# Weights behind the down product: two ScalarE relus and one VectorE subtraction in place of relu, product, copy and subtraction

## The chip, the cores and the metric

One Trainium2 chip, 8 cores, one batch element of the graph network per core. The cores do not talk to each other; each runs the same program on its own 1024 tokens. The metric is the device time of the slowest core in microseconds (us). A core has TensorE (PE, matrix products into PSUM), ScalarE (ACT), VectorE (DVE), GpSimd (POOL) and SyncE (SP), which here only issues transfers. PEld is TensorE's weight load.

## The reference, cut to what matters

```python
def _L0_ffn_ref(x, Wg, bg, bias, W1, b1, W2, b2):        # D=128, 8 experts of 256, top 2
    gate_logits = x_flat @ Wg + bg + bias
    topk_vals, topk_idx = jax.lax.top_k(gate_logits, TOP_K)
    topk_w = jax.nn.softmax(topk_vals, axis=-1)
    combine = (one_hot(topk_idx, NUM_EXPERTS) * topk_w[..., None]).sum(axis=1)
    h = jax.nn.relu(jnp.einsum('td,edh->teh', x_flat, W1) + b1)
    y = jnp.einsum('teh,ehd->ted', h, W2) + b2
    out = jnp.einsum('ted,te->td', y, combine)
x = x + gnn(layernorm(x), adj)      # attention over 1024 nodes, 4 heads, masked by adj
x = x + ffn(layernorm(x))           # all 8 experts are computed for every token
```

The order of arithmetic in question is the last but one: a token's hidden vector h of an expert may be multiplied by its routing weight before the down product, or the product y after it; the sum over the experts is the same. Since every product with w1 and w2 keeps float32 accuracy from float32r operands, each operand is held as an upper part (the value as TensorE takes it) and a lower part (the value less its upper part), and three products are added: upper x upper, lower weight x upper, upper weight x lower.

## The kernel before, in words

Tokens lie in two halves ("query blocks", c = 0 and 1) of QC = 512 columns. The attention runs through 16 steps (two halves by 8 key blocks); behind it stand, for each half, the output projection, a residual with normalisation (statistics, `centre`, `norm2`), a second normalisation (`stats3`, `norm3`), the turn of the normed tokens (`turn_x2`), the gate product (`gates`), twelve small VectorE steps that choose two experts and their weights (`choose`), and the turn of the weights (`turn_comb`). For half 0 this is done in the attention's last steps; for half 1 it is threaded between the first experts of half 0.

The expert stage has 16 rounds n (8 experts of half 0, then 8 of half 1). Per round TensorE runs `up(n)` (six matmuls of 128x512 into one of two pairs of PSUM banks, `scores`), and `down(n)` (six matmuls). Between them, for each of two 128-row parts k of the hidden layer: ScalarE writes relu(up + b1) to `relu` (L782), VectorE multiplies by the routing weight into `weighted` (L1070), ScalarE copies that to the upper part `hid_hi` (L790), and GpSimd (L425) or VectorE (L1078, for one k of round 3 and of rounds 6 to 15) subtracts to the lower part `hid_lo`. All downs of a half add into one bank, `pden`, onto the turned residual and the b2 term (L622, L625), and ScalarE copies it out (L796) in two halves of 256 columns.

The weights of experts 0 and 1 are spread over the 128 partitions by TensorE (`pick` times `combT`, L611, into `pctx`); those of experts 2 to 7 go to DRAM and come back as one broadcast transfer each (`spread`, SP's queue).

Nothing plans the order at run time. Each engine works through its own list, in the order in which the code issues it, and waits on semaphores; a waiting instruction holds up everything behind it on its engine. The order of each list is written out by hand, by tests such as `if n == 4` in the loops over the rounds. On TensorE `up(n+1)` comes just before `down(n-2)`.

## Time and profile before

| | us |
|---|---|
| median of 3 runs | 172.24 (172.03 to 173.64) |
| the profiled execution, slowest core | 172.17 |
| its span on core 4, first to last instruction | 170.3 |
| spans of the other cores | 164.6 to 169.3 |
| busy: PE / DVE / ACT / POOL | 138.4 / 124.7 / 105.0 / 81.5 |

The span leaves out 1.9 us around the first and the last instruction. The cores reach the expert stage at different times (their inputs arrive at different times), and then take about equally long for it; core 4 is the slowest. The busy time of PE counts matmuls that overlap, so two matmuls issued 0.23 us apart show as 0.39 us each. The busy shares are averages over the attention, where VectorE and ScalarE are the fuller ones, and the expert stage from about 103 us on.

### The profile page before, as it was taken

The numbers are of one execution on the slowest core, as the hardware profiler recorded it, in microseconds if no ns is written. First come the engines' busy times: TensorE is split into PE (matmuls) and PEld (weight loads), VectorE is DVE, ScalarE is ACT, GpSimd is POOL, SyncE is SP. The second block draws the span as 40 slices with busy tenths as digits, with TensorE's granted clock in tenths as the row PEclk, the third lists the DMA queues.
The fourth block names the chain that finished last, engine by engine and source line by source line (L and its number), as shares of the span: only waits on it lengthen the run. The fifth ranks groups of instructions, "written<-read, shape, count | busy, mean of one in ns | idle before, by whom it ended". The sixth has DMA issues, their size and how long they took to land. (4 is left out here: it accounts for less than half of the span.)

```text
span 170.3 us, 2089 instructions; the slowest of 8 cores (164.6 to 170.3 us)
## 1 busy us (share of the span) xinstructions
PE 138.4 (81%) x646; PEld 75.2 (44%) x646; DVE 124.7 (73%) x212; ACT 105.0 (62%) x171; POOL 81.5 (48%) x83
## 2 busy tenths in 40 slices
PE   6439968499977999757956879799199999999992
PEld 6425625122222222312211226578078776778760
DVE  0257796399998885965455639599977985899991
ACT  3123635678859788337727695583664878768751
POOL 7101999000599435150199423266539535244670
PEclk9965999969999999996597899999855999999999
DMA  4699973969600000000000000039200008500001
GB/s 114 131 297 340 331 257 123 243 188 212 220 5 2 4 0 0 0 2 0 0 0 4 0 0 0 5 35 259 80 2 0 0 4 235 195 5 0 0 0 62
DMA packets 6554, 14.28 MB, mean 84 GB/s; under 512 B 752, under 2 KB 1408, under 8 KB 6416
## 3 DMA queue, kind: packets, MB, share of 16 engines
q1 hardware_dynamic: 6256, 13.68, 27.4%
q10 hardware_dynamic: 288, 0.48, 1.5%
q8 instruction: 5, 0.08, 0.3%
q14 instruction: 5, 0.04, 0.1%
HBM read 12.55 MB, written 1.61 MB: 83 GB/s over the span
## 5 line engine op out<-in xcount | busy, mean ns | idle before, releaser
L696 ACT ACTIVATE probs<-clipped 128x1024 f32<-128x1024 f32 x32 | 33.7, 1054 | 26.4 <-DVE clipped L877 26.3
L425 POOL TENSOR_TENSOR hid_lo<-weighted,hid_hi 128x512 fp32r<-128x512 f32 x21 | 29.4, 1413 | 25.3 <-ACT hid_hi L790 25.3
L877 DVE SCALAR_TENSOR_TENSOR clipped<-scores,adj 128x1024 f32<-128x1024 f32 x32 | 38.1, 1214 | 0.3 <-PE scores L480 0.3
L335 POOL TENSOR_TENSOR ctxs<-ctxs,part_ctx 128x512 f32<-128x512 f32 x14 | 17.9, 1278 | 29.4 <-DVE part_ctx L892 29.4
L480 PE MATMUL scores<-stack_q,stack_k 128*128 128x512 f32 x64 | 25.4, 481 | 7.6 <-DVE clipped L877 7.1
L480 PEld LDWEIGHTS scores<-stack_q,stack_k 128*128 128x128 f32 x64 | 10.4, 203 | 35.8 <-DVE clipped L877 20.6
L492 PE MATMUL pden<-probs,ones 128*32 128x512 f32 x128 | 18.8, 659 | 8.1 <-ACT lnden L703 5.2
L782 ACT ACTIVATE relu<-scores,consts 128x512 f32<-128x512 f32 x32 | 20.2, 684 | 7.2 <-PE scores L598 7.1
L504 PE MATMUL pctx<-probs,v 128*32 128x512 f32 x128 | 18.8, 662 | 0.0
L790 ACT ACTIVATE hid_hi<-weighted 128x512 fp32r<-128x512 f32 x32 | 18.4, 632 | 0.1
L892 DVE TENSOR_TENSOR part_ctx<-pctx,rden 128x512 f32<-128x512 f32 x14 | 9.6, 686 | 9.8 <-issue 7.4
L1070 DVE TENSOR_TENSOR weighted<-relu,spread 128x512 f32<-128x512 f32 x24 | 16.3, 727 | 0.2 <-ACT relu L782 0.2
L1078 DVE TENSOR_TENSOR hid_lo<-weighted,hid_hi 128x512 fp32r<-128x512 f32 x11 | 14.0, 1283 | 2.1 <-ACT hid_hi L790 2.0
L598 PE MATMUL scores<-x_hi,w_hi 128*128 128x512 f32 x32 | 13.5, 423 | 0.0
L598 PE MATMUL scores<-x_lo,w_hi 128*128 128x512 f32 x32 | 13.1, 410 | 0.0
L598 PE MATMUL scores<-x_hi,w_lo 128*128 128x512 f32 x32 | 13.1, 410 | 0.0
L631 PE MATMUL pden<-hid_hi,w_hi 128*128 128x512 f32 x32 | 11.5, 442 | 0.0
L634 PE MATMUL pden<-hid_lo,w_hi 128*128 128x512 f32 x32 | 11.1, 420 | 0.1
L340 POOL TENSOR_SCALAR w_hi<-w_raw 128x512 fp32r<-128x512 f32 x8 | 5.8, 730 | 10.2 <-DMA w_raw<-in_w 10.2
L342 POOL TENSOR_TENSOR w_lo<-w_raw,w_hi 128x512 fp32r<-128x512 f32 x8 | 10.3, 1284 | 0.7
L631 PE MATMUL pden<-hid_hi,w_lo 128*128 128x512 f32 x32 | 10.6, 413 | 0.0
L709 ACT ACTIVATE rden<-lnden 128x512 f32<-128x512 f32 x16 | 9.9, 618 | 0.0
(147 smaller groups left out, 199.8 us busy)
## 6 DMA issues: line engine op xcount, KB each, us to landing
adj<-in_adj SPq DMA_DIRECT2D x8, 512.0 KB, 13.8
spread<-comb_rows_dram SPq DMA_DIRECT2D x12, 256.0 KB, 4.9
w_raw<-in_w SPq DMA_DIRECT2D x1, 1024.0 KB, 13.7
stack_k<-qk_parts SPq DMA_DIRECT2D x4, 256.0 KB, 4.1
stack_q<-qk_parts SPq DMA_DIRECT2D x4, 256.0 KB, 5.5
w_raw<-in_w SPq DMA_DIRECT2D x4, 256.0 KB, 7.3
xall<-in_x SPq DMA_DIRECT2D x2, 256.0 KB, 6.1
out_dram<-lnden SPq DMA_DIRECT2D x4, 128.0 KB, 1.8
```

Source lines behind the costliest of these rows:

```text
L335: pool.tensor_tensor(ctxs[qc][:, :], ctxs[qc][:, :], part_ctx[g % 2][:, :], ALU.add).then_inc(s_add, 1)
L425: pool.tensor_tensor(hid[n % HIDS][1][:, k, :], act_m[n % HIDS][:, k, :], hid[n % HIDS][0][:, k, :].bitcast(F32), ALU.subtract).then_inc(( ...
L480: q = pe.matmul(sc[pair][:, i, :], stack[1][:, h, P * k:P * (k + 1)], stack[0][:, h, QC * qc:QC * (qc + 1)], start=True, stop=True)
L492: q = pe.matmul(pden[DH * h:DH * (h + 1), :], ones[:, :], probs[g % 3][:, h, :], start=True, stop=True)
L504: q = pe.matmul(pctx[g % 2][DH * h:DH * (h + 1), :], v[:, k, DH * h:DH * (h + 1)], probs[g % 3][:, h, :], start=True, stop=True)
L598: q = pe.matmul(sc[n % 2][:, k, :], w[:, e, cols], x[:, :], start=(at == 0), stop=(at == 2))
L631: pe.matmul(pden[:, :], w[:, e, P * k:P * (k + 1)], hi[:, k, :], start=False, stop=False)
L696: act.activation(probs[g % 3][:, heads, :], clipped[g % 2][:, heads, :], ACT.Exp, scale=CLIP / HALF)\
L782: act.activation(act_r[n % 2][:, k, :], sc[n % 2][:, k, :], ACT.Relu, bias=b1[:, e * HC + k:e * HC + k + 1]).then_inc(s_relu, 1)
L790: act.activation(hid[n % HIDS][0][:, k, :], act_m[n % HIDS][:, k, :], ACT.Copy).then_inc(s_hh, 1)
L877: dve.scalar_tensor_tensor(out=clipped[g % 2][:, heads, :], in0=sc[pair][:, :, :], scalar=-HALF, in1=bound[:, qc, k, :].unsqueeze(1).to_br ...
L1070: dve.tensor_tensor(act_m[n % HIDS][:, k, :], act_r[n % 2][:, k, :], weight, ALU.mult)\
```

## The change

ScalarE now applies relu twice to each bank of the up product: once into the upper part `hid_hi` (rounded to float32r), once in place, back into the PSUM bank. VectorE subtracts the first from the second and has the lower part. GpSimd no longer subtracts. The hidden layer carries no weight; `down(n)` writes a bank of its own (`pctx`, two in turn), VectorE multiplies that by the spread weight into one of four buffers `yw`, and GpSimd adds it to the accumulator `acc` in SBUF (the last round's is added by VectorE, in two halves). The accumulator starts from a copy by ScalarE of the turned residual with its b2 term (`base`, `copy_base`). The weights of experts 0 and 1 of half 0 are copied from PSUM to `spread` by ScalarE (`copy_weight`); in half 1 all eight come by transfer. Up runs two rounds ahead of down throughout, and the places of the half-1 steps in the loops are others.

```diff
@@ TensorE
-                if n >= 2:
-                    pe.wait_ge(s_relu, HC * (n - 1))
...
+                    if n >= 2:
+                        pe.wait_ge(s_hl, HC * (n - 2) + k + 1)
...
+            def base(c):
+
+                pe.wait_ge(s_cT, c + 1)
...
+                    pe.wait_ge(s_acc_in, 1)
...
             def down(n):
...
+                if n < 2:
+                    pe.wait_ge(s_pc, G - 1 + n)
+                else:
+                    pe.wait_ge(s_yw, n - 1)
...
             up(0)
             up(1)
-            turn_comb(0)
-            out_project(1)
-            for e in range(SPREAD_PE):
-                spread_weight(0, e)
-            up(2)
-            for n in range(NQ * E + 2):
+            for n in range(NQ * E):
                 if n == 1:
-                    up(3)
-                if 3 <= n < last_expert:
-                    up(n + 1)
+                    spread_weight(0)
+                    spread_weight(1)
+                    base(0)
+                if n == 5:
+                    gates(1)
+                if n == 7:
+                    turn_comb(1)
+                down(n)
+                if n == 0:
+                    turn_comb(0)
+                    out_project(1)
+                if n + 2 < NQ * E:
+                    up(n + 2)
                 if n == 4:
                     turn_x2(1)
-                if E <= n < E + SPREAD_PE:
-                    spread_weight(1, n - E)
-                if n >= 2:
-                    down(n - 2)
-                if n == 4:
-                    gates(1)
-                if n == 6:
-                    turn_comb(1)
+                if n == 8:
+                    base(1)
@@ ScalarE
+            def upper_hidden(n, k):
+                act.wait_ge(s_up, HC * n + k + 1)
+                if n >= HIDS and k == 0:
+                    act.wait_ge(s_dn, n - HIDS + 1)
+                bank, upper = sc[n % 2][:, k, :], hid[n % HIDS][0][:, k, :]
...
+                act.activation(upper, bank, ACT.Relu, bias=bias).then_inc(s_hh, 1)
+                act.activation(bank, bank, ACT.Relu, bias=bias).then_inc(s_relu, 1)
...
+            for n in range(NQ * E):
+                if n == 2:
+                    copy_comb(0)
+                    copy_weight(0)
+                    copy_weight(1)
+                if n == 3:
+                    copy_base(0)
+                if n == 9:
+                    copy_base(1)
                 for k in range(HC):
...
+                    upper_hidden(n, k)
+                if n == 2:
                     rstd_of(mv2[:, :, :], rstd2[:, :], s_mv2, 2, s_eps2, s_r2)
...
+                if n == 3:
                     rstd_of(mv3[:, :, :], rstd3[:, :], s_mv3, 2, s_eps3, s_r3)
                 if n == 5:
+                    copy_x2(1)
+                if n == 6:
                     exp_difference(1)
-            copy_y(1)
+                if n == 7:
+                    copy_comb(1)
@@ VectorE
+            def lower_hidden(n, k):
+
+                dve.wait_ge(s_hh, HC * n + k + 1)
+                dve.wait_ge(s_relu, HC * n + k + 1)
...
             for n in range(NQ * E + 1):
                 if n <= last_expert:
                     for k in range(HC):
-                        weighted(n, k)
-                if n - 1 in LOWER_BY_DVE:
-                    lower_hidden(n - 1)
+                        lower_hidden(n, k)
+                if 1 <= n <= last_expert:
+                    weigh_y(n - 1, slice(0, QC), True)
                 if n == 0:
+                    residual(1)
+                if n == 1:
                     stats2(1)
-                if n == 1:
+                if n == 2:
                     centre(1)
                     norm2(1)
+                if n == 3:
                     stats3(1)
-                if n == 2:
+                if n == 4:
                     norm3(1)
-                if n == 4:
+                if n == 6:
                     for step in range(BEFORE_EXP):
                         choose(1, step)
-                if n == 5:
+                if n == 7:
                     for step in range(BEFORE_EXP, TOP_STEPS):
                         choose(1, step)
@@ GpSimd
+            def add_y(n):
+
+                c = n // E
+                pool.wait_ge(s_acc_in, c + 1)
+                pool.wait_ge(s_yw, n + 1)
...
+                pool.tensor_tensor(acc[c][:, :], acc[c][:, :], yw[n % YWS][:, :], ALU.add).then_inc(s_acc, 1)
+
+            for n in range(last_expert):
+                if n == 5:
                     lower_x2()
+                add_y(n)
```

The first place where the order counts is VectorE's list behind the choice of half 0, up to `norm3` of half 1. L897/L883 are the residual, L904/L890 and L908/L894 the statistics, L915/L901 `centre`, L926/L912 `norm2`, L935/L921 `norm3`; L1070 multiplies the hidden layer by the weight. Before:

```order
L897 TENSOR_TENSOR res<-pden,xn 128x512
L1070 TENSOR_TENSOR weighted0<-relu0,pctx0 128x512 x2
L904 BN_STATS st2<-res 128x6 x4
L908 BN_AGGR mv2<-st2 128x2 x4
L1070 TENSOR_TENSOR weighted1<-relu1,pctx1 128x512 x2
L915 SCALAR_TENSOR_TENSOR res<-res,mv2,rows 128x128 x4
L926 SCALAR_TENSOR_TENSOR xall<-res,rstd2,xall 128x128 x4
L904 BN_STATS st3<-xall 128x6 x4
L908 BN_AGGR mv3<-st3 128x2 x4
L1070 TENSOR_TENSOR weighted2<-relu0,spread 128x512 x2
L935 TENSOR_SCALAR x2<-xall,mv3,rstd3 128x128 x4
```

After, where L1044 is the subtraction of the lower part and L1059 the product of the down result with the weight:

```order
L894 BN_AGGR mv2<-st2 128x2 x4
L1044 TENSOR_TENSOR hid_lo2<-scores0,hid_hi2 128x512 x2
L1059 TENSOR_TENSOR y_weighted1<-pctx1,spread 128x512
L901 SCALAR_TENSOR_TENSOR res<-res,mv2,rows 128x128 x4
L912 SCALAR_TENSOR_TENSOR xall<-res,rstd2,xall 128x128 x4
L1044 TENSOR_TENSOR hid_lo0<-scores1,hid_hi0 128x512 x2
L1059 TENSOR_TENSOR y_weighted2<-pctx0,spread 128x512
L890 BN_STATS st3<-xall 128x6 x4
L894 BN_AGGR mv3<-st3 128x2 x4
L1044 TENSOR_TENSOR hid_lo1<-scores0,hid_hi1 128x512 x2
L1059 TENSOR_TENSOR y_weighted3<-pctx1,spread 128x512
L921 TENSOR_SCALAR x2<-xall,mv3,rstd3 128x128 x4
```

Between the first statistics (L908, now L894) and `norm3` stood two groups of L1070, of rounds 1 and 2; now there stand three groups of subtractions, of rounds 2, 3 and 4, each with a weighting behind it, and another subtraction, weighting and residual stand ahead of the statistics.

The second place is ScalarE's list around the exponential of the choice of half 1 (`chosen`) and the copies behind `turn_comb(1)` (`combT1`, `comb_rows`). L782 is the relu and L790 the upper part. Before:

```order
L782 ACTIVATE relu0<-scores0,consts 128x512 x2
L730 ACTIVATE chosen<-chosen 128x32
L790 ACTIVATE hid_hi2<-weighted2 128x512 x2
L782 ACTIVATE relu1<-scores1,consts 128x512 x2
L734 ACTIVATE combT1<-misc 16x512
L737 ACTIVATE comb_rows<-misc 8x512
L790 ACTIVATE hid_hi0<-weighted0 128x512 x2
L782 ACTIVATE relu0<-scores0,consts 128x512 x2
```

After, where L771 writes the upper part and L772 the bank:

```order
L772 ACTIVATE scores0<-scores0,consts 128x512
L718 ACTIVATE chosen<-chosen 128x32
L771 ACTIVATE hid_hi1<-scores1,consts 128x512
L772 ACTIVATE scores1<-scores1,consts 128x512
L771 ACTIVATE hid_hi1<-scores1,consts 128x512
L772 ACTIVATE scores1<-scores1,consts 128x512
L722 ACTIVATE combT1<-misc 16x512
L725 ACTIVATE comb_rows<-misc 8x512
L771 ACTIVATE hid_hi2<-scores0,consts 128x512
```

Before, the exponential stood behind the upper parts of round 4 and the relus of round 6; now it stands behind all four operations of round 6. Between it and the copies stood the upper parts of round 5 and the relus of round 7; now stand the four operations of round 7.

## Rows read from the trace of the kernel before

**Rows 1.** Chain of waits, core 4: start us, us, what.
```profile
107.86 0.62 PE misc L536 x4
108.48 0.91 PE pden L516 x8
...
123.73 1.12 PE misc L523 x4
...
136.59 0.62 PE misc L536 x4
...
148.24 0.44 PE pden L622 x4
148.67 0.66 PE pden L625 x2
...
156.53 1.40 PE scores L598 x6
...
166.66 0.51 PE pden L634
...
167.20 0.38 ACT lnden L796
```

**Rows 2.** Stretches of core 4: busy us of PE, PEld, DVE, ACT, POOL; clock.
```profile
120.00:125.00 5.00, 1.27 (x5) 1.25 (x6) 5.00 (x9) 2.60 (x6) 2.49 (x2) 0.73 0.08 31
125.00:130.00 5.00, 5.00 (x17) 4.25 (x16) 2.94 (x5) 4.20 (x8) 3.89 (x3) 0.50 0.00 2
130.00:135.00 5.00, 5.00 (x18) 3.93 (x18) 4.86 (x11) 2.48 (x6) 3.03 (x4) 0.75 0.00 0
...
155.00:160.00 5.00, 5.00 (x23) 4.05 (x22) 4.88 (x6) 4.34 (x8) 2.32 (x3) 1.00 0.00 0
```

**Rows 3.** Groups by line from 100 us on: busy us, mean ns, idle before.
```profile
L782 ACT ACTIVATE relu<-scores,consts 128x512 f32<-128x512 f32 x32 | 20.2, 684 | 7.2 <-PE scores L598 7.1
L790 ACT ACTIVATE hid_hi<-weighted 128x512 fp32r<-128x512 f32 x32 | 18.4, 632 | 0.1
...
L1070 DVE TENSOR_TENSOR weighted<-relu,pctx 128x512 f32<-128x512 f32 x8 | 5.1, 679 | 2.4 <-PE pctx L611 2.4
L335 POOL TENSOR_TENSOR ctxs<-ctxs,part_ctx 128x512 f32<-128x512 f32 x3 | 3.8, 1270 | 7.5 <-DVE part_ctx L892 7.5
```

**Rows 4.** DVE's timeline, 102 to 124 us: start, us, what, count.
```profile
104.48 0.43 DVE L968 TENSOR_TENSOR x<-x,ties 128x256 f32<-128x256 f32 x1
...
107.61 0.19 DVE L989 TENSOR_TENSOR comb<-comb 128x32 f32<-128x32 f32 x1
...
112.11 0.38 DVE L908 BATCH_NORM_AGGREGATE mv<-st 128x2 f32<-128x6 f32 x4
...
113.58 1.49 DVE L915 SCALAR_TENSOR_TENSOR res<-res,mv,rows 128x128 f32<-128x128 f32 x4
115.10 3.10 DVE L926 SCALAR_TENSOR_TENSOR xall<-res,rstd,xall 128x128 f32<-128x128 f32 x4
118.24 0.88 DVE L904 BATCH_NORM_STATS2 st<-xall 128x6 f32<-128x128 f32 x4
119.15 0.38 DVE L908 BATCH_NORM_AGGREGATE mv<-st 128x2 f32<-128x6 f32 x4
...
120.62 3.05 DVE L935 TENSOR_SCALAR x<-xall,mv,rstd 128x128 f32<-128x128 f32 x4
```

**Rows 5.** DVE's timeline in the choice of half 1.
```profile
129.23 1.36 DVE L963 TENSOR_TENSOR x<-logit 128x256 f32<-128x256 f32 x1
```

**Rows 6.** POOL's timeline, 110 to 137 us.
```profile
114.81 2.72 POOL L425 TENSOR_TENSOR hid_lo<-weighted,hid_hi 128x512 fp32r<-128x512 f32 x2 [0.68 <-ACT hid_hi L790]
...
127.34 4.38 POOL L425 TENSOR_TENSOR hid_lo<-weighted,hid_hi 128x512 fp32r<-128x512 f32 x3
```

**Rows 7.** ACT's timeline, 108 to 126 us; in brackets the idle time ahead.
```profile
119.57 0.30 ACT L669 ACTIVATE mv<-mv,eps 128x4 f32<-128x4 f32 x1 [3.16 <-DVE mv L908]
```

**Rows 8.** Stretches of core 0, columns as in rows 2.
```profile
120.00:125.00 5.00, 2.29 (x9) 1.91 (x10) 5.00 (x7) 3.10 (x7) 2.68 (x3) 0.82 0.00 0
125.00:130.00 5.00, 5.00 (x24) 4.27 (x23) 4.00 (x7) 3.99 (x8) 5.00 (x4) 0.84 0.01 2
```

**Rows 9.** Transfers: KB each, us from issue to landing.
```profile
spread<-comb_rows_dram SPq DMA_DIRECT2D x12, 256.0 KB, 4.9
```

More of the change, by code:

```diff
@@ L67, in chunk_of @@
     return g // TB, g % TB
-def done_by(n, by_dve):
-    return sum((m in LOWER_BY_DVE) == by_dve for m in range(n + 1))
 def build(nc, t):
@@ L137, in build @@
         combT = [sb(f"combT{c}", [2 * E, QC], F32R) for c in range(NQ)]
-        pick = sb("pick", [2 * E, E, P], F32R)
-        ysb = lnden
+        yw = [sb(f"y_weighted{i}", [P, QC]) for i in range(YWS - 2)]
+        acc = lnden
         with ExitStack() as attention:
@@ L596, in up @@
                     cols = slice(P * k, P * (k + 1))
[L597 to L604 removed]
+                    if n >= 2:
+                        pe.wait_ge(s_hl, HC * (n - 2) + k + 1)
+                    bank = sc[n % 2][:, k, :]
@@ L611, in spread_weight @@
-                pe.matmul(pctx[e][:, :], pick[:, e, :], combT[c][:, :], start=True, stop=True).then_inc(s_cb, 1)
-            def down(n):
-                c, e = divmod(n, E)
-                if e == 0:
-                    if c == 0:
-                        pe.wait_ge(s_res, 2)
-                    else:
-                        pe.wait_ge(s_ye, 2 * c)
-                    for i in range(TC):
-                        pe.matmul(pden[:, P * i:P * (i + 1)], xall[:, TC * c + i, :], ident[:, :], start=(i == 0), stop=False,
-                                  is_transpose=True)
-                    for part in b2:
-                        pe.matmul(pden[:, :], part[:, :], combT[c][:, :], start=False, stop=False)
+                    pe.wait_ge(s_res, 2)
+                else:
+                    pe.wait_ge(s_acc_in, 1)
@@ new lines, in base @@
+                for i in range(TC):
+                    pe.matmul(pden[:, P * i:P * (i + 1)], xall[:, TC * c + i, :], ident[:, :], start=(i == 0), stop=False,
+                              is_transpose=True)
+                for last, part in enumerate(b2):
+                    q = pe.matmul(pden[:, :], part[:, :], combT[c][:, :], start=False, stop=(last == 1))
+                q.then_inc(s_base, 1)
+            def down(n):
+                e = n % E
+                if n < 2:
+                    pe.wait_ge(s_pc, G - 1 + n)
+                else:
+                    pe.wait_ge(s_yw, n - 1)
@@ L626, in down @@
                 hi, lo = hid[n % HIDS]
                 w_hi, w_lo = w_parts[1]
+                out = pctx[n % 2][:, :]
                 pe.wait_ge(s_hh, HC * (n + 1))
-                for w in (w_hi, w_lo):
+                for at, w in enumerate((w_hi, w_lo)):
                     for k in range(HC):
-                        pe.matmul(pden[:, :], w[:, e, P * k:P * (k + 1)], hi[:, k, :], start=False, stop=False)
+                        pe.matmul(out, w[:, e, P * k:P * (k + 1)], hi[:, k, :], start=(at == 0 and k == 0), stop=False)
@@ L632, in down, with spread_weight @@
                 for k in range(HC):
-                    wait_lower(pe, n, k)
-                    q = pe.matmul(pden[:, :], w_hi[:, e, P * k:P * (k + 1)], lo[:, k, :], start=False,
-                                  stop=(e == E - 1 and k == HC - 1))
+                    pe.wait_ge(s_hl, HC * n + k + 1)
+                    q = pe.matmul(out, w_hi[:, e, P * k:P * (k + 1)], lo[:, k, :], start=False, stop=(k == HC - 1))
                 q.then_inc(s_dn, 1)
+            def spread_weight(e):
+                if e == 0:
+                    pe.wait_ge(s_pick, 1)
+                    pe.wait_ge(s_cr, 1)
+                else:
+                    pe.wait_ge(s_spe, e)
+                pe.matmul(misc[:, :], pick[:, e, :], combT[0][:, :], start=True, stop=True).then_inc(s_cb, 1)
```

174 lines of the change are left out of this document (64 added, 110 removed).

## The prediction

> **What bounds the kernel now.** I read the chain of waits first, since it names the engine that sets the end at each moment. From about 137 us it is TensorE alone: six up matmuls take 1.40 us [rows 1], so twelve take 2.80 us a round, and the stretch from 155 to 160 us has TensorE busy 5.00 of 5.00 at full clock [rows 2]. Between 108 and 137 us the chain is another: it runs through half 1's own preparation. The weights of half 0 are turned at 107.86, the output of half 1 projected at 108.48, half 1's normed tokens turned at 123.73 and its weights turned at 136.59 [rows 1], and what fills the gaps is VectorE: the first statistics are ready at 112.49, `centre` and `norm2` run from 113.58 to 118.20, the second statistics end at 119.53, `norm3` at 123.67 [rows 4]. ScalarE has nothing to do for 3.16 us before the second statistics [rows 7]; TensorE works 1.27 of the 5 us from 120 to 125 and then at a granted clock of 0.50, 1.2 GHz of 2.4 [rows 2]. So the expert stage has two laws: until the weights of half 1 are turned, the latency of that preparation through VectorE's and ScalarE's lists; behind it, TensorE's 2.80 us a round.
>
> **Prices.** A ScalarE pass of 128x512 out of PSUM is busy 20.2 us over 32, 0.63 us each, one out of SBUF 0.575 us [rows 3]. In the change all four passes of a round read PSUM, and two write it. No row shows ScalarE writing a bank: from below 0.5, from above 0.7 us (a first pass shows as 0.684 us [rows 3], the longest that the same read has); I take 0.60, between the two sorts, so 2.40 us a round. That is the same work for ScalarE as before (two of 0.63, two of 0.575) and below TensorE's 2.80. A VectorE pass with one operand in PSUM takes 0.65 us (5.1 us over 8 [rows 3]). Both kinds that the change brings, the subtraction out of the bank and the weighting of the down result, are of that form, three a round, 1.95 us. GpSimd's add takes 1.27 us [rows 3], one a round. None of the four engines is too full for 2.80 us; the sum of busy time decides nothing here, and the order does.
>
> **GpSimd against VectorE.** A pass of VectorE with both operands in SBUF is held while GpSimd works: 0.43 us for 256 elements free, 1.36 us for the same size while GpSimd subtracts [rows 4, 5 and 6], 0.93 us per GpSimd operation. `norm2` takes 3.10 us beside two such subtractions [rows 4, 6]. The passes with a PSUM operand are not held (0.65 us each, over the same stretches). I price each add that starts beside a SBUF-only step at 0.93 us. The Trainium skill ("SBUF — State Buffer", section "🔬 SBUF: two separate sides") has it stricter: the one that starts first holds the shared pair of ports for its whole instruction and the other fully blocks. By that rule five adds that start just ahead of such a step would cost 1.27 us each instead of 0.93, 1.7 us more on the sum below; the sum goes by the rows.
>
> **The change part by part, on core 4's clock.**
> - *Start of the experts.* Rounds 0 and 1 no longer wait for the weights, but `down(0)` now stands ahead of `turn_comb(0)` and `out_project(1)` on TensorE, and its last two matmuls wait for VectorE's subtraction, which stands behind the choice (ends 107.80 [rows 4]): 109.1. Then 0.45, 0.62 and 0.91 us: the residual can start at 111.1 instead of 109.4.
> - *First statistics.* VectorE now does the residual (111.75), round 1's subtractions (113.05), then the weighting of round 0, for which the weight must be copied: `copy_comb` 110.2 to 111.4, `up(2)` until 112.5, the spread matmul 0.45, ScalarE's copy 0.60: 113.55. With the weighting 114.2, with the statistics (1.3 us, as 118.24 to 119.53 [rows 4]) 115.5, against 112.49: 3.0 us late.
> - *`centre` and `norm2`.* Ahead of them now stand round 2's subtractions, and ScalarE gets to round 2 only after the second weight copy (114.6): 117.0, plus 0.65 and 0.65 is 118.3, against 113.58. They take 4.6 us as before (two adds in place of two subtractions): 122.9.
> - *Second statistics.* Round 3's subtractions and a weighting go first (1.95 us), then 1.3: 126.15, against 119.53.
> - *`norm3`.* On ScalarE `rstd3` stands behind round 3 and ahead of round 4. It waits for the statistics, and round 4's four passes wait with it; VectorE's `norm3` in turn stands behind round 4's subtractions. So 0.5, 2.4, 0.65 and 0.65 us: 130.35. `norm3` with one add beside it 3.05 − 0.93 = 2.1: 132.45, against 123.67, 8.8 us late. Before, only two passes of VectorE stood there.
> - *The choice.* Turn 1.1 [rows 1], two copies 1.2, round 6 on ScalarE 2.4, subtraction and weighting 1.3: 138.45. The choice before took from 129.23 [rows 5] to 136.59, less one pair of products, 6.1 us, with three GpSimd subtractions beside its start [rows 6]; with one held pass fewer 5.2 us, in two parts of 2.6. Between the parts now stand the exponential (0.25), the whole of round 7 on ScalarE (2.4) and a subtraction and weighting (1.3), because the exponential waits ahead of round 7 on ScalarE and the second part behind its subtractions on VectorE. `turn_comb(1)`: 138.45 + 5.2 + 3.95 = 147.6, against 136.59, **11.0 us late**. TensorE meanwhile has only `up(8)`: it stands idle some 6 to 7 us, since `turn_comb(1)` is ahead of `down(7)`.
> - *From there to the last matmul*, before 167.17 − 136.59 = 30.6 us. Now: turn 0.62, copies 1.2, round 8 on ScalarE 2.4, subtraction 0.65, two matmuls 0.45, 5.3 us; `up(10)` 1.40, `base(1)` 1.10 [rows 1], its copy 0.6 (ahead of round 9 on ScalarE), round 9 2.4, 0.65, 0.45, 6.6 us; then five ups and six downs at 1.40, 15.4 us. In all 27.3: last matmul at 174.9, 7.7 us late. The 3.3 us won here are the waits at the end of before, where down waited for the lower part.
> - *Tail.* Before: two copies from PSUM of 0.38 and 0.28 us [rows 1]. Now two half weightings and two half adds on VectorE, 0.35 us each, and 0.2 us for the add of round 14 on GpSimd: 1.6, so 1.0 us more.
> - *Without price:* that the pick rows are made earlier and smaller and the b2 rows go through another buffer lies far ahead, under the attention. The weight transfers of half 1 are eight instead of six and start after `copy_comb(1)`; one lands 4.9 us after issue [rows 9], at about 156, when round 8's weighting has a subtraction of round 9 at about 157 ahead of it. That cover is one us; if it went, each us late would be a us on the end.
>
> The sum is 7.7 + 1.0 = 8.7 us. To it comes the clock. Before, a TensorE pause from 119.9 to 123.7 was followed by about 10 us at half clock on core 4 ((0.27 + 0.50 + 0.25) x 5 x 2 [rows 2]) but 3.4 us on core 0 ((0.18 + 0.16) x 5 x 2 [rows 8]). After the longer pause before `turn_comb(1)` TensorE has 0.62 + 4.2 us of work beside a ScalarE path of 5.3: 4 us at half clock make that path 1.5 us longer, the whole of it at half clock 4.2. I take 1.5, since part of the slow time falls into the pause. Profiled execution 172.17 + 8.7 + 1.5 = **182.4 us**; the median stands 0.07 above it, which changes nothing.
>
> **Rivals.**
> - *The adds hold nobody* (they start late, or between VectorE's steps): five times 0.93 less, and no slow clock, 172.17 + 8.7 − 4.7 = 176.2. For it: GpSimd does one operation a round instead of one or two. Against: each add is released by the weighting just ahead of the SBUF-only step. 0.2.
> - *The clock stays down*: 4.2 us there and up to 1.7 more where `gates` and `down(5)` stand before the choice: 172.17 + 8.7 + 5.9 = 186.8. 0.15.
> - *The other side.* The preparation is not delayed, because the rounds it stands behind now start without weights: ScalarE has rounds 0 and 1 done before the choice ends. Then only the last stage changes, −3.3 + 1.0 = −2.3, 169.9 us. It decides at `turn_comb(1)`: faster if it starts before 136.6 + 2.3 = 138.9 on core 4's clock. Against: both lists put whole rounds ahead of each step of half 1. 0.06 for faster, 0.06 for a delay of one to four us that just cancels the gain.
> - *ScalarE's write into the bank is dear.* Above 0.8 us the four passes exceed TensorE's 2.80 us a round; at 1.0 us for each writing pass a round takes 3.2, 0.8 more for each of the four rounds in the chain and 0.4 for each of the eight behind it, 182.4 + 3.2 + 3.2 = 188.8. 0.03.
>
> My forecast itself, 178 to 186, has 0.5. One per cent is 1.7 us, about what a measurement of this kernel tells from no change: faster 0.06, same 0.06, slower 0.88. The range runs from the first rival to the second, 176 to 187.
>
> **What would show it.** In the profile of the changed kernel `centre` some 4 to 5 us, `norm3` 8 to 9 us and `turn_comb(1)` 10 to 11 us later against the end of half 0's choice than before; ScalarE idle ahead of `rstd3` and ahead of the exponential; TensorE idle for over 4 us ahead of `turn_comb(1)`; rounds 10 to 15 at 2.80 us with no wait; writing passes of ScalarE at 0.6 us. I am wrong if `turn_comb(1)` comes less than 4 us late, if a writing pass takes over 0.7 us, or if TensorE waits in rounds 10 to 15.

## The result, and the profile after it

The changed kernel takes 183.2 us (median of 4 runs, 182.36 to 184.69) against 172.6 us for the kernel before (4 runs, 172.03 to 173.64), a ratio of 1.064 with a 95% interval of 1.058 to 1.069. The forecast was 182.4 us, 176 to 187. The profiled execution took 182.36 us, its span on core 4 is 180.6 us, 1.8 us are outside it. Every kernel has slower executions now and then, often with the cores of one die at a lower clock: medians here are over all executions, ratios and intervals over the others alone.

Where the time lies I read first from five marks, each taken on every core's timeline and counted from the end of half 0's choice (the last L989 step before the experts; L975 after). The rows are means over the eight cores; in brackets core 4, on whose clock the forecast was made.

| us from the end of half 0's choice | before | after | difference |
|---|---|---|---|
| `centre` starts | 5.8 (5.8) | 10.3 (10.3) | +4.6 (+4.5) |
| `turn_x2(1)` starts | 15.9 (15.9) | 24.2 (23.8) | +8.3 (+7.8) |
| `turn_comb(1)` starts | 28.6 (28.8) | 38.7 (39.2) | +10.1 (+10.4) |
| last matmul ends | 59.7 (59.4) | 69.9 (69.2) | +10.1 (+9.9) |
| span ends | 62.9 (62.5) | 74.9 (74.3) | +12.0 (+11.8) |

So in the mean the loss is complete when the weights of half 1 are turned; from there to the last matmul nothing is won and nothing lost, and the tail adds 1.8. The cores do not agree at the turn: it starts at 38.3 to 38.4 us on cores 0 to 3 and 5, and at 39.2 to 39.6 on cores 4, 6 and 7.

ScalarE's timeline on core 4 (start, us, line, operation, what, count; in brackets the idle time ahead and what ended it) shows the mechanism, as [rows 7] do for before:

```profile
123.80 0.30 ACT L655 ACTIVATE mv<-mv,eps 128x4 f32<-128x4 f32 x1 [5.25 <-DVE mv L894]
124.13 0.21 ACT L657 ACTIVATE rstd<-mv 128x4 f32<-128x4 f32 x1
124.25 0.67 ACT L771 ACTIVATE hid_hi<-scores,consts 128x512 fp32r<-128x512 f32 x1
124.82 0.65 ACT L772 ACTIVATE scores<-scores,consts 128x512 f32<-128x512 f32 x1
...
139.05 0.23 ACT L718 ACTIVATE chosen<-chosen 128x32 f32<-128x32 f32 x1 [4.89 <-DVE chosen L956]
139.19 0.67 ACT L771 ACTIVATE hid_hi<-scores,consts 128x512 fp32r<-128x512 f32 x1
...
146.21 0.59 ACT L722 ACTIVATE combT<-misc 16x512 fp32r<-16x512 f32 x1 [4.64 <-PE misc L518]
...
154.44 0.60 ACT L776 ACTIVATE lnden<-pden 128x512 f32<-128x512 f32 x1 [4.61 <-PE pden L595]
```

Four times ScalarE stands still for 4.6 to 5.3 us in front of one small step of half 1, with four passes of a round queued behind it. The first such place was 3.16 us before [rows 7].

TensorE's timeline on core 4 from 125 us on, the rows with idle time ahead of them, and the stretches of core 4 (columns as in [rows 2]):

```profile
126.22 0.70 PE L610 MATMUL pctx<-hid_hi,w_hi 128*128 128x512 f32 x2 [2.29 <-ACT hid_hi L771]
130.09 0.66 PE L505 MATMUL misc<-ident,x 128*128 128x128 f32 x4 [0.72 <-DVE x L921]
132.01 1.38 PE L512 MATMUL misc<-consts,x2s 128*128 128x8 f32 x8 [1.26 <-ACT x_hi L714]
145.55 0.62 PE L518 MATMUL misc<-ident,comb 128*40 128x128 f32 x4 [3.69 <-DVE comb L975]
156.92 1.19 PE L610 MATMUL pctx<-hid_hi,w_hi 128*128 128x512 f32 x2 [2.51 <-ACT hid_hi L771]
```

```profile
130.00:135.00 5.00, 3.64 (x16) 3.15 (x17) 3.22 (x6) 3.37 (x6) 2.51 (x2) 0.75 0.00 0
135.00:140.00 5.00, 5.00 (x14) 3.85 (x14) 2.74 (x6) 0.95 (x3) 1.56 (x1) 0.56 0.00 0
140.00:145.00 5.00, 1.86 (x8) 1.14 (x7) 3.88 (x8) 1.57 (x3) 1.26 (x1) 1.00 0.00 0
145.00:150.00 5.00, 4.45 (x15) 3.56 (x16) 1.19 (x5) 3.57 (x6) 0.00 (x0) 0.66 0.02 3
150.00:155.00 5.00, 4.40 (x21) 3.11 (x19) 1.22 (x2) 0.56 (x2) 1.29 (x1) 1.00 0.79 186
155.00:160.00 5.00, 3.08 (x8) 2.49 (x9) 2.84 (x5) 4.64 (x9) 1.15 (x1) 0.66 0.75 286
```

Three times the granted clock is low (0.75 and 0.56, then 0.66, then 0.66): it is at 1.2 GHz for part of these stretches. Each time the low stretch contains a TensorE pause or stands behind one, but not every pause shows a low clock beside it: from 140 to 145 us TensorE works 1.86 of 5 us at a granted clock of 1.00. The first of the three explains the late turn on core 4. `gates(1)` (L512) and `down(5)` behind it run slowly, and VectorE's last weighting ahead of the choice waits for them:

```profile
136.25 0.69 DVE L1059 TENSOR_TENSOR y_weighted<-pctx,spread 128x512 f32<-128x512 f32 x1 [1.30 <-PE pctx L613]
```

Cores 6 and 7 have the same wait (1.33 and 1.08 us), the other five have none. The pause ahead of `turn_comb(1)` is longer there: 5.4 to 5.5 us on the five, 3.7 on cores 4 and 6, 5.0 in the mean of all.

From 160 us on core 4 has the full clock. Cores 2 and 3 are at 0.81 there, and need 32.7 and 32.8 us from the turn to the last matmul where the other six need 30.0 to 31.2; what brings the 0.81 no run shows. A stretch of core 2:

```profile
160.00:165.00 5.00, 5.00 (x20) 4.15 (x20) 3.06 (x5) 3.75 (x7) 1.84 (x2) 0.81 0.00 0
```

On core 4 TensorE has no pause from 160 us on; the chain of waits (start, us, what) shows a round every 2.80 us:

```profile
166.88 0.93 PE pctx L610 x4
167.82 0.47 PE pctx L613 x2
168.28 0.23 PE scores L580
...
169.68 0.93 PE pctx L610 x4
```

### The profile page after: what moved, and what is told of

The parts are those of the page before. It is cut to its first block, busy times and chain, and to the rows that moved or that the text cites. A ratio compares the mean times of both kernels' runs of the same rounds, so it can differ in the third digit from the quotient of the medians.

```text
span 180.6 us, 2102 instructions; the slowest of 8 cores (176.9 to 180.6 us)
## 1 busy us (share of the span) xinstructions
PE 140.4 (78%) x644; PEld 75.6 (42%) x644; DVE 117.6 (65%) x220; ACT 106.9 (59%) x171; POOL 71.0 (39%) x77
## 4 chain that ended last, share of the span: by engine, by line
PE 21%; DVE 12%; ACT 8%; issue 8%; POOLq 1%; POOL 1%; DVEq 0%; ACTq 0%
PE pctx L610 7%; PE pctx L613 4%; ACT hid_hi L771 2%; PE scores L580 2%; ACT scores L772 2%; PE scores L581 2%; PE scores L582 2%; DVE y_weighted L1059 2%; DVE res L901 2%; DVE clipped L863 1%; DVE hid_lo L1044 1%; DVE x L954 1%; ACT x L701 1%; PE misc L512 1%; PE misc L505 1%
## 5 line engine op out<-in xcount | busy, mean ns | idle before, releaser
L410 POOL TENSOR_TENSOR lnden<-lnden,y_weighted 128x512 f32<-128x512 f32 x15 | 19.7, 1312 | 50.3 <-DVE y_weighted L1059 37.0
L1044 DVE TENSOR_TENSOR hid_lo<-scores,hid_hi 128x512 fp32r<-128x512 f32 x32 | 21.7, 688 | 21.3 <-ACT scores L772 21.3
L462 PEld LDWEIGHTS scores<-stack_q,stack_k 128*128 128x128 f32 x64 | 10.2, 199 | 33.6 <-DVE clipped L863 19.3
L474 PE MATMUL pden<-probs,ones 128*32 128x512 f32 x128 | 17.9, 630 | 8.2 <-ACT lnden L689 5.3
L771 ACT ACTIVATE hid_hi<-scores,consts 128x512 fp32r<-128x512 f32 x32 | 22.2, 694 | 2.6 <-PE scores L582 2.6
L772 ACT ACTIVATE scores<-scores,consts 128x512 f32<-128x512 f32 x32 | 21.5, 671 | 0.0
L486 PE MATMUL pctx<-probs,v 128*32 128x512 f32 x128 | 19.6, 688 | 0.0
L610 PE MATMUL pctx<-hid_hi,w_hi 128*128 128x512 f32 x32 | 12.3, 469 | 5.4 <-ACT hid_hi L771 5.4
L613 PE MATMUL pctx<-hid_lo,w_hi 128*128 128x512 f32 x32 | 12.3, 458 | 1.4 <-DVE hid_lo L1044 1.1
L1059 DVE TENSOR_TENSOR y_weighted<-pctx,spread 128x512 f32<-128x512 f32 (+1 forms) x17 | 11.1, 650 | 1.9 <-PE pctx L613 1.3
L610 PE MATMUL pctx<-hid_hi,w_lo 128*128 128x512 f32 x32 | 11.3, 438 | 0.0
L327 POOL TENSOR_TENSOR w_lo<-w_raw,w_hi 128x512 fp32r<-128x512 f32 x8 | 10.3, 1286 | 0.7
L325 POOL TENSOR_SCALAR w_hi<-w_raw 128x512 fp32r<-128x512 f32 x8 | 5.9, 734 | 10.2 <-DMA w_raw<-in_w 10.2
```

Source lines behind the costliest of these rows:

```text
L410: pool.tensor_tensor(acc[c][:, :], acc[c][:, :], yw[n % YWS][:, :], ALU.add).then_inc(s_acc, 1)
L462: q = pe.matmul(sc[pair][:, i, :], stack[1][:, h, P * k:P * (k + 1)], stack[0][:, h, QC * qc:QC * (qc + 1)], start=True, stop=True)
L474: q = pe.matmul(pden[DH * h:DH * (h + 1), :], ones[:, :], probs[g % 3][:, h, :], start=True, stop=True)
L486: q = pe.matmul(pctx[g % 2][DH * h:DH * (h + 1), :], v[:, k, DH * h:DH * (h + 1)], probs[g % 3][:, h, :], start=True, stop=True)
L610: pe.matmul(out, w[:, e, P * k:P * (k + 1)], hi[:, k, :], start=(at == 0 and k == 0), stop=False)
L613: q = pe.matmul(out, w_hi[:, e, P * k:P * (k + 1)], lo[:, k, :], start=False, stop=(k == HC - 1))
```

## Experiments

Nine kernels ran beside the kernel before, in three groups; its medians there were 172.62, 172.81 and 172.74 us. Ratios are to the kernel before of the same group; the changed kernel's own median, 183.2 us, is from the first measurement. The question was first what makes half 1's preparation late (the order of the lists, or GpSimd's adds), then what eats the time behind it, then whether order or arithmetic decides.

### The second part of the choice, one round earlier (choice_whole)

```diff
                 if n == 6:
-                    for step in range(BEFORE_EXP):
-                        choose(1, step)
-                if n == 7:
-                    for step in range(BEFORE_EXP, TOP_STEPS):
+                    for step in range(TOP_STEPS):
                         choose(1, step)
```

> The changed kernel with one edit: VectorE does all twelve steps of half 1's choice in round 6, ahead of round 7's subtractions, instead of five in round 6 and seven in round 7. Theory (the lists' order sets the time): the chain loses ScalarE's four passes of round 7 (2.4 us), a subtraction and a weighting (1.3 us) and one of the two adds of GpSimd beside the choice (0.9 us), so the turn of half 1's weights comes 4 to 4.6 us earlier, and the end too: about 178.8 us. Rival (TensorE's work and its clock set the time from there): TensorE only waits elsewhere, and the time falls by 1 us or less, to 182 or above.

177.3 us, ratio 1.024 [1.017, 1.032]. `turn_comb(1)` starts 34.4 us after half 0's choice instead of 38.7: 4.3 us, within the 4 to 4.6 expected. The last matmul comes even 6.1 us earlier, as TensorE's idle time ahead of the turn falls from 10.6 to 6.1 us and its busy time by 1.9 us (table below). On core 4 the pause just ahead of the turn is 0.65 instead of 3.69 us:

```profile
136.54 0.61 PE L518 MATMUL misc<-ident,comb 128*40 128x128 f32 x4 [0.65 <-DVE comb L975]
```

One moved block in one list is worth 5.9 of the 10.6 us by the medians. The two intervals, 1.017 to 1.032 here and 1.058 to 1.069 for the changed kernel, do not touch.

### GpSimd's add on one column (adds_small)

The add of the weighted products is done on one of 512 columns, so most of the sum over the experts is missing.

```diff
-                pool.tensor_tensor(acc[c][:, :], acc[c][:, :], yw[n % YWS][:, :], ALU.add).then_inc(s_acc, 1)
+                pool.tensor_tensor(acc[c][:, 0:1], acc[c][:, 0:1], yw[n % YWS][:, 0:1], ALU.add).then_inc(s_acc, 1)
```

> The changed kernel with GpSimd's add cut to one column of 512, which leaves out nearly all of the sum over the experts. Theory (GpSimd holds VectorE's steps that have both operands in SBUF): four stretches shrink, centre with norm2 by 1.8 us, norm3 by 0.9, the two parts of the choice by 0.95 and 0.9, and the tail by 0.9 us, since it no longer waits for round 14's add: 4.6 + 0.9 = 5.5 us less, 177.7 us. Rival (the adds hold nobody, the stretched rows are VectorE's own): only the tail shrinks, 182.3 us.

177.3 us, ratio 1.025 [1.016, 1.033]. In the mean of the cores the turn comes 4.2 us earlier, and the tail is 0.8 us shorter. VectorE's and GpSimd's timelines on core 4 of the changed kernel:

```profile
116.64 2.97 DVE L901 SCALAR_TENSOR_TENSOR res<-res,mv,rows 128x128 f32<-128x128 f32 x4
...
123.39 0.38 DVE L894 BATCH_NORM_AGGREGATE mv<-st 128x2 f32<-128x6 f32 x4
...
127.94 2.10 DVE L921 TENSOR_SCALAR x<-xall,mv,rstd 128x128 f32<-128x128 f32 x4
...
137.07 0.42 DVE L949 TENSOR_TENSOR x<-logit 128x256 f32<-128x256 f32 x1
...
137.53 1.39 DVE L954 TENSOR_TENSOR x<-x,ties 128x256 f32<-128x256 f32 x1
...
142.88 0.41 DVE L958 TENSOR_REDUCE rank<-x 128x32 f32<-128x256 f32 x1
143.32 1.08 DVE L961 SCALAR_TENSOR_TENSOR chosen<-rank,chosen 128x32 f32<-128x32 f32 x1
```

```profile
116.34 1.30 POOL L410 TENSOR_TENSOR lnden<-lnden,y_weighted 128x512 f32<-128x512 f32 x1 [10.51 <-ACT lnden L776]
117.81 1.39 POOL L410 TENSOR_TENSOR lnden<-lnden,y_weighted 128x512 f32<-128x512 f32 x1 [0.17 <-POOL lnden L410]
...
128.15 1.29 POOL L410 TENSOR_TENSOR lnden<-lnden,y_weighted 128x512 f32<-128x512 f32 x1 [4.16 <-DVE y_weighted L1059]
...
137.07 1.56 POOL L410 TENSOR_TENSOR lnden<-lnden,y_weighted 128x512 f32<-128x512 f32 x1 [2.60 <-DVE y_weighted L1059]
143.09 1.26 POOL L410 TENSOR_TENSOR lnden<-lnden,y_weighted 128x512 f32<-128x512 f32 x1 [4.46 <-DVE y_weighted L1059]
```

and four of these steps of VectorE on core 4 with the small adds:

```profile
115.22 1.13 DVE L901 SCALAR_TENSOR_TENSOR res<-res,mv,rows 128x128 f32<-128x128 f32 x4
...
124.67 1.11 DVE L921 TENSOR_SCALAR x<-xall,mv,rstd 128x128 f32<-128x128 f32 x4
...
131.95 0.42 DVE L954 TENSOR_TENSOR x<-x,ties 128x256 f32<-128x256 f32 x1
...
136.78 0.19 DVE L961 SCALAR_TENSOR_TENSOR chosen<-rank,chosen 128x32 f32<-128x32 f32 x1
```

The same instructions are 1.84 (`centre`), 0.99 (`norm3`), 0.97 and 0.89 us (two steps of the choice) shorter, 4.7 us together. Five adds at 0.93 us were in the sum, also 4.7 us; in the mean of the cores 4.2 of it show at the turn. The rival that the adds hold nobody falls.

### Both lists rearranged, with the new arithmetic (prep_first)

The arithmetic and the passes of the changed kernel are kept; each step of half 1's preparation behind its residual stands one to three rounds earlier on TensorE, ScalarE and VectorE, and the turn of half 0's weights and the output projection of half 1 stand ahead of `down(0)`. One thing more than order differs: the weight of expert 1 is spread through one of the `pctx` banks instead of through `misc`, with a wait of `down(1)` for its copy. VectorE's list, as an example:

```diff
-                if 1 <= n <= last_expert:
-                    weigh_y(n - 1, slice(0, QC), True)
                 if n == 0:
                     residual(1)
-                if n == 1:
                     stats2(1)
-                if n == 2:
+                if n == 1:
                     centre(1)
                     norm2(1)
-                if n == 3:
                     stats3(1)
-                if n == 4:
+                if n == 2:
                     norm3(1)
+                if 1 <= n <= last_expert:
+                    weigh_y(n - 1, slice(0, QC), True)
-                if n == 6:
+                if n == 3:
...
-                if n == 7:
+                if n == 4:
```

> The changed kernel's arithmetic with other lists: half 1's statistics, norms, turn, gates and choice one to three rounds earlier on every engine, turn of half 0's weights and output projection ahead of down(0), the two weight copies behind each other, the base copy of half 1 one round later. Theory (the order cost the time, not the arithmetic): the turn of half 1's weights comes some 23 us after half 0's choice ends, instead of 39 us now and 29 us in the kernel before; TensorE then works at 2.80 us a round, and the whole takes 166 to 169 us. Rival (four ScalarE passes a round, the separate adds and the longer tail cost by themselves): it stays at 172 us or above.

164.4 us, ratio 0.953 [0.945, 0.960]: faster than both kernels, and below the 166 to 169 us that the theory expected. The turn starts 20.7 us after half 0's choice, 8 us earlier than in the kernel before and 18 earlier than in the changed one; some 23 us had been expected. Of TensorE's timeline on core 4 between 106 and 150 us one row has idle time ahead, and the stretches (columns as in [rows 2]) show the granted clock at full:

```profile
124.43 0.61 PE L518 MATMUL misc<-ident,comb 128*40 128x128 f32 x4 [1.28 <-DVE comb L974]
```

```profile
105.00:120.00 15.00, 15.00 (x72) 11.31 (x71) 13.57 (x44) 12.37 (x25) 3.87 (x3) 1.00 0.38 108
120.00:125.00 5.00, 3.68 (x18) 2.42 (x17) 4.79 (x13) 4.85 (x9) 1.29 (x1) 1.00 0.00 0
125.00:155.00 30.00, 29.62 (x127) 22.86 (x125) 20.89 (x33) 23.08 (x39) 14.39 (x12) 1.00 0.26 80
```

### The early pick in the kernel before (before_pick)

The edit in full also routes the b2 rows through another buffer, as the change does, with a wait of ScalarE for it.

```diff
-                pool.wait_ge(s_stk, STACK_LOADS * 16)
-                pool.wait_ge(s_stq, STACK_LOADS * 16)
...
-        pick = sb("pick", [2 * E, E, P], F32R)
...
+        pick = sb("pick", [2 * E, SPREAD_PE, P], F32R)
```

> The kernel before with one part of the change alone: the pick rows of GpSimd for two experts instead of eight (256 columns instead of 1024), in a buffer of their own, without the wait for the stacks. Theory: GpSimd is no longer 3.1 us late at that place, the mask step of VectorE that it held for 2.44 us takes 0.86, and the whole attention ends 1.5 us earlier: 171.1 us against 172.6. Rival: the 1.5 us between the two profiled executions is only how the inputs arrived: no change, 172.6 us.

173.1 us (10 runs), ratio 1.000 [0.994, 1.006]. In the profiled executions one mask step of VectorE on core 4 had been held in before, and not after (VectorE's timeline of before, then of after):

```profile
47.20 2.44 DVE L865 TENSOR_SCALAR adj<-adj 128x1024 f32<-128x1024 int32 x1
```

```profile
47.29 0.86 DVE L851 TENSOR_SCALAR adj<-adj 128x1024 f32<-128x1024 int32 x1
```

With the early pick it is 0.86 here too, yet the time does not move: the interval reaches 0.6% down, 1.0 us, and 1.5 us lies outside it. So the unpriced edit gives nothing that the time of the whole kernel shows.

### Filler matmuls in the two pauses (warm2)

14 matmuls whose result nobody reads stand ahead of `turn_comb(1)` and 9 ahead of `down(9)`, the first group behind a wait for the first step of half 1's choice, the second behind one for its weight rows on ScalarE, so that they fill the pauses.

```diff
                 if n == 7:
+                    pe.wait_ge(s_top, TOP_STEPS + 1)
+                    for i in range(14):
+                        pe.matmul(misc[:, :], w_parts[0][0][:, 0, 0:P], x2p[1][0][:, :], start=True, stop=True)
                     turn_comb(1)
+                if n == 9:
+                    pe.wait_ge(s_cr, 2)
+                    for i in range(9):
+                        pe.matmul(misc[:, :], w_parts[0][0][:, 0, 0:P], x2p[1][0][:, :], start=True, stop=True)
```

> The changed kernel with matmuls that nobody reads in TensorE's two long pauses: 14 ahead of the turn of half 1's weights and 9 ahead of down(9). Theory (each pause is followed by slow matmuls, and those after the turn stand on the chain): the stretch from the turn of half 1's weights to the last matmul, 31.2 us in the mean over the cores now, against 27.3 by the sum at full clock, falls to 27.5 to 28.5; the time falls by about 3 us, to 180. Rival (ScalarE's passes cover TensorE's slow matmuls there, and the 31.2 us are waits of another kind): less than 1 us.

180.7 us, ratio 1.044 [1.034, 1.054]. That is 2.5 us less than the changed kernel's 183.2. From the turn to the last matmul it takes 28.2 us instead of 31.2 (mean of the cores), with the same work in it and 9 matmuls more. Stretches of core 4:

```profile
140.00:145.00 5.00, 2.81 (x15) 1.99 (x15) 3.54 (x9) 0.55 (x1) 1.26 (x1) 1.00 0.00 0
145.00:150.00 5.00, 4.55 (x20) 3.22 (x19) 1.98 (x3) 3.02 (x6) 0.40 (x1) 1.00 0.09 19
150.00:155.00 5.00, 4.78 (x22) 3.25 (x21) 0.75 (x2) 3.04 (x6) 0.89 (x1) 1.00 0.51 196
155.00:160.00 5.00, 5.00 (x23) 3.85 (x22) 4.15 (x7) 4.75 (x9) 2.60 (x2) 1.00 0.79 261
```

The two 0.66 stretches are gone. Seven of the eight cores now have the full clock from the turn to the last matmul; core 2 has 0.66 in the stretch at its turn. The fillers take no step of the kernel away; what they change is what TensorE does in the pauses. On the six cores that never showed 0.81 in the changed kernel it takes 28.1 us instead of 30.6, so I put 2.6 us down to the slow clock behind the pauses. The other 0.4 us of the mean are the 0.81 on cores 2 and 3 of that execution.

### Round 14's weighting ahead of round 15's last subtraction (tail, prep_first_tail)

```diff
                     for k in range(HC):
+                        if n == last_expert and k == 1:
+                            weigh_y(n - 1, slice(0, QC), True)
                         lower_hidden(n, k)
-                if 1 <= n <= last_expert:
+                if 1 <= n < last_expert:
                     weigh_y(n - 1, slice(0, QC), True)
```

> The changed kernel with VectorE's weighting of round 14 put between the two subtractions of round 15 instead of behind them. Theory (the tail was sized too short because round 14's add starts only when VectorE has done round 15's subtractions): the add starts 0.8 us earlier, and the stretch from last matmul to end falls from 5.0 to about 4.2 us; 182.4 us. Rival (the last matmul then waits for the later subtraction): what is won is lost again, 183.2 us.

> prep_first with the edit of tail as well. Theory: 0.5 to 0.8 us less than prep_first, some 163.7 us. Rival: no change, 164.4 us.

The tail measures 4.2 us from the last matmul to the end of the span instead of 5.0 in both pairs. The times are 182.7 us (ratio 1.055 [1.043, 1.067]) and 164.0 us (0.949 [0.941, 0.957]), 0.5 and 0.4 below the kernels without it; the intervals overlap, so the times alone show no gain. The rival is right in part: in prep_first_tail the last matmul ends 0.2 to 0.3 us later on every core (51.1 us behind half 0's choice instead of 50.9), and the span 0.6 us earlier (55.3 instead of 55.9). What the edit removes is this wait, on VectorE's timeline of the changed kernel:

```profile
177.04 0.43 DVE L1093 TENSOR_TENSOR lnden<-lnden,y_weighted 128x256 f32<-128x256 f32 x1 [0.95 <-POOL lnden L410]
```

GpSimd's add of round 14 is released by the weighting behind both subtractions, takes 1.26 us, and the last add waits for it.

### The same medicine for the kernel before (before_prep, before_prep2)

The first moves half 1's steps one round earlier in the kernel before, on all three engines; its VectorE list:

```diff
-                if n == 2:
                     norm3(1)
-                if n == 4:
+                if n == 3:
                     for step in range(BEFORE_EXP):
                         choose(1, step)
-                if n == 5:
+                if n == 4:
```

The second turns the weights two rounds earlier than the kernel before and does the whole choice behind round 3; its VectorE list against the first's:

```diff
-                    for step in range(BEFORE_EXP):
-                        choose(1, step)
-                if n == 4:
-                    for step in range(BEFORE_EXP, TOP_STEPS):
+                    for step in range(TOP_STEPS):
                         choose(1, step)
```

> The kernel before with half 1's preparation moved ahead in its lists too: norm3 ahead of round 2's products, and turn, gates, both parts of the choice and the turn of the weights one round earlier. If the order alone makes prep_first fast, the kernel before should gain as well: turn of half 1's weights 2.5 to 4 us earlier than 28.6 us behind half 0's choice, and the time about 2 to 3 us less, 170 us. If the changed arithmetic is what allows it (the rounds' products need the weights of half 0 here, GpSimd subtracts beside VectorE's steps), the turn moves by under 2 us and the time stays within 1 us of 172.6. Neither theory lets it reach 164 us, since GpSimd's operations hold VectorE's steps of both operands in SBUF for 7 us here and three to four are left in prep_first.

> The kernel before, half 1's norm3 ahead of round 2's products, turn_x2(1) and gates(1) one round earlier, and in addition the whole choice of half 1 directly behind round 3's products and turn_comb(1) two rounds earlier than in the kernel before. Read so far: with the turn one round earlier TensorE's idle time from the end of half 0's choice to turn_comb(1) was 5.26 us in the mean over the cores against 5.43, and the turn itself only put one more round (2.6 us) behind itself, so the time did not move. Theory 1 (TensorE's idle time is what counts, and it stands where VectorE's and ScalarE's latency puts it, in this arithmetic mostly ahead of turn_x2(1) and gates(1)): turn_comb(1) starts at about 24.5 us against 26.6, TensorE's idle time stays at 5 to 6 us, since the turn now stands ahead of one more round that it could have worked on, and the median is 172 to 174. Theory 2 (what the kernel before lacks is only a deep enough move): idle time falls to 3 us or less and the median to 169 to 170.5. Theory 3 (the weighting that stands ahead of down in this arithmetic is put off by the choice and TensorE runs dry before the turn): idle time over 7 us, 175 or more.

172.75 us (0.999 [0.995, 1.003]) and 173.0 us (1.002 [0.998, 1.006]): nothing, although the turn comes 2.0 and 5.2 us earlier. For before_prep the time is as the second theory has it (within 1 us); the turn, 2.0 us earlier, lies between what the two asked. For before_prep2 it is theory 1, with the idle time at 6.1 us. The reason shows when TensorE's time from half 0's choice to the last matmul is split, as means over the cores, from the timelines (us from the end of half 0's choice for the two marks):

| us | turn starts | TensorE idle ahead of it | idle behind it | busy in all | last matmul |
|---|---|---|---|---|---|
| before | 28.6 | 5.4 | 0.0 | 54.3 | 59.7 |
| before_prep | 26.6 | 5.3 | 0.0 | 55.1 | 60.3 |
| before_prep2 | 23.4 | 6.1 | 0.1 | 54.6 | 60.8 |
| after | 38.7 | 10.6 | 2.5 | 56.8 | 69.9 |
| choice_whole | 34.4 | 6.1 | 2.9 | 54.9 | 63.8 |
| adds_small | 34.5 | 7.0 | 2.6 | 55.1 | 64.7 |
| prep_first | 20.7 | 1.3 | 0.0 | 49.6 | 50.9 |

An earlier turn in the kernel before only has more rounds behind it: what sets the end is idle time plus busy time, in which the half-clock time is counted, and their sum stays (59.7, 60.3 and 60.8 us). In before_prep2 the idle time stands in two places on core 4:

```profile
116.99 1.11 PE L523 MATMUL misc<-ident,x 128*128 128x128 f32 x4 [4.15 <-DVE x L935]
126.83 1.04 PE L536 MATMUL misc<-ident,comb 128*40 128x128 f32 x4 [2.83 <-DVE comb L989]
```

In prep_first `turn_x2(1)` has no wait of its own. Of its 8.9 us against the kernel before (59.7 − 50.9) 4.1 are idle time and 4.7 busy time; [rows 2] show where most of the latter was: two 5 us stretches of core 4 in which TensorE was busy throughout had a granted clock of 0.50 and 0.75, which is (0.50 + 0.25) x 5 = 3.75 us of work less than at the full clock. I have not built the kernel before with TensorE's list set exactly as in prep_first, so how much of the 8.9 us a better order could give to the old arithmetic stays open; the two moves tried give none.

## Why the prediction came out as it did

Step by step on core 4, from the end of half 0's choice (107.80 in [rows 4], 106.32 after):

| us | forecast | measured |
|---|---|---|
| first statistics end | 7.7 | 7.5 |
| `centre` starts | 10.5 | 10.3 |
| `norm2` ends | 15.1 | 14.5 |
| second statistics end | 18.4 | 17.5 |
| `norm3` ends | 24.7 | 23.7 |
| `turn_comb(1)` starts | 39.8 | 39.2 |
| last matmul ends | 68.6 | 69.2 |
| span ends | 72.7 | 74.3 |

- **The preparation through both lists** held as a mechanism: 11.0 us forecast, 10.4 measured on core 4 (10.1 in the mean). Some luck is in the 10.4: the turn came at 39.2 us on core 4 and at 38.3 on the cores with no wait for `down(5)`, so 0.9 us of it is slow clock ahead of the choice, which the sum had at nothing and only a rival priced; the rows' own sum was 1.5 us too long. choice_whole takes away 3.7 us of passes and 0.9 us for one add, and measures 4.3; adds_small takes away the adds, 4.7 in the sum, and measures 4.2. prep_first takes it all away with the same passes. The cause of the loss is the order of the lists, and within it the adds that run beside a SBUF-only step.
- **TensorE's pause ahead of `turn_comb(1)`** was forecast at 6 to 7 us, with over 4 us as the sign. It is 5.0 in the mean and 3.7 on core 4, which misses the sign: the slow matmuls there fill part of it.
- **The prices** held: on the changed kernel's page the pass that writes the upper part has a mean of 694 ns, the one that writes the bank 671, and both start 0.57 us apart:

```profile
L771 ACT ACTIVATE hid_hi<-scores,consts 128x512 fp32r<-128x512 f32 x32 | 22.2, 694 | 2.6 <-PE scores L582 2.6
L772 ACT ACTIVATE scores<-scores,consts 128x512 f32<-128x512 f32 x32 | 21.5, 671 | 0.0
```

  The rival of a dear bank write falls. The longest single writing pass on core 4 shows 0.70 us, just at the mark of 0.7 that the prediction set; but a row's length overlaps the next pass, the pitch is what counts, and four passes take 2.28 us of it (2.40 in the sum).
- **From the turn to the last matmul: mis-sized twice.** Forecast −3.3 at full clock and +1.5 for the clock, −1.8 in all; measured −0.6 on core 4 and 0.0 in the mean. warm2 has the full clock there and takes 28.1 us on seven cores, where the forecast was 27.3 and the kernel before takes 30.6: −2.5, not −3.3. And the slow clock costs 2.0 us on core 4 (30.0 against 28.1) and 2.6 in the mean of the six cores without 0.81, not 1.5. The forecast reckoned with one pause. There are two, and the second, ahead of `down(9)` (2.51 us), comes from ScalarE's wait for the base product, whose price was in the chain but not in the clock.
- **The tail: mis-sized.** +1.0 forecast, +1.9 on core 4 (+1.8 in the mean). The forecast gave round 14's add on GpSimd 0.2 us; the wait for it is 0.95 on core 4, and tail and adds_small both take 0.8 off.
- **Without price: when core 4 reached the experts.** Its attention ended 1.5 us sooner in the profiled execution (107.80 and 106.32), 0.25 us in the mean of the cores, and before_pick shows that the early pick is not worth 1.5 us. The eight weight transfers of half 1, also without price, cost nothing: on core 4 VectorE goes from round 9's subtraction straight on to round 8's weighting at 158.04. On core 4 the misses sum to −0.6 (up to the turn) +1.2 (to the last matmul) +0.9 (tail) −1.5 = 0.0 against the forecast's 182.4, which is why the total of the profiled execution agrees to 0.1 us. That is luck by cancellation, not accuracy: against half 0's choice the expert stage is 11.8 us longer, where 10.2 was forecast.
- **The rival "the clock stays down"** (186.8) was right in kind about both places and too dear in each: it put 4.2 us behind the turn, where 2.6 are measured, and up to 1.7 ahead of the choice, where cores 4, 6 and 7 show 0.9 to 1.3 and the other five nothing.
- **The other side** asked for `turn_comb(1)` before 138.9. It came at 145.55, on a clock that had started 1.5 us sooner. prep_first shows that it was a matter of where the steps stand, not a property of the new arithmetic.

## To carry to other kernels

When arithmetic moves from one side of a matmul to the other, place the latency-bound chain that runs beside it anew: in in-order lists a small step waits for a whole round ahead of it, and a round waits behind it. Here one misplaced block of steps cost the turn 4 us, and all of them 18. Judge a reordering by the sum of the bounding engine's idle and slow-clock time, not by how early a mark comes: in the kernel before the turn moved 5.2 us and the end not at all. Look at a long pause of TensorE twice, once as idle time and once for the clock behind it: the pauses of 5.0 and 2.5 us here cost 2.6 us more behind them, while one of 1.28 us in prep_first left the granted clock at 1.00.

## What the runs showed of the hardware

- A GpSimd add holds VectorE for the rest of its own duration. L961 starts 0.23 us into the add at 143.09 and ends 0.05 us behind it (144.40, 144.35); L954 starts 0.46 us into the add at 137.07 and ends 0.29 behind it. The Trainium skill ("SBUF — State Buffer", section "🔬 SBUF: two separate sides") says that the one that starts first has the shared ports for its whole instruction and the other fully blocks; these rows agree within 0.2 us, once the part of the add that had already passed is taken off. The 1.27 us each that the prediction worked out from it asked for steps that are held from the add's start; L954 and L961 came later into theirs, and L949, which starts with an add, held it instead.
- Not every VectorE step is held. The statistics L894 at 123.39 take 0.38 us, wholly inside the add that runs from 122.71 to 123.99, the same as with the small adds. L958, a reduction with one SBUF operand, overlaps the add at 143.09 for 0.2 us; it started first, and neither of the two is longer for it (0.41 and 1.26 us). The passes seen held here are L901 (2.97 against 1.13 us), L921 (2.10 against 1.11), L954 (1.39 against 0.42) and L961 (1.08 against 0.19).
- It works both ways: the add at 137.07 starts with L949 (0.42 us at 137.07) and takes 1.56 us, where adds with no such step at their start take 1.26 to 1.30. Cut to one column it takes 0.47 us in the same place and 0.19 elsewhere.
- ScalarE writes float32 back into the PSUM bank that it reads at no cost against a write to SBUF: 0.57 us from pass to pass for both.
- Matmuls whose result nobody reads, put into TensorE's pauses, kept the granted clock at 1.00 behind them on seven of eight cores (0.66 and 0.66 on core 4 without them), and the kernel became 2.5 us faster by the medians.
